# Feed-forward in straight code with fp32r weight turns, and the masked stage's first two tiles turned in its last step

### Which function is being tuned?

```python
x = x + _L0_attn_ref(_layernorm(x), ...)                  # attention
# feed-forward; dq1, dq2, dq3 are w1, w2, w3 rounded to 4-bit codes per block of 64; 1376 hidden columns
gate = jnp.einsum('bsd,hd->bsh', xn, dq1)
up = jnp.einsum('bsd,hd->bsh', xn, dq2)
x = x + jnp.einsum('bsh,dh->bsd', jax.nn.silu(gate) * up, dq3)
# masked stage: weight with 32x32 blocks struck out where the block's mask sums to 0
x = x + jnp.einsum('bsk,nk->bsn', _layernorm(x), w_masked)
# last stage: 64 experts of rank 16, the best 16 of each row weighted by a softmax
scores = xf @ Wr.T
...
h = jnp.einsum('nd,krd->nkr', xf, A)
x = x + jnp.einsum('nkr,kdr->nd', h * G[:, :, None], B) * SCALING
```

### Which lines change?

- The feed-forward loop is written out in straight code on the four engines that had it.
- The feed-forward's weights are loaded into fp32r tiles and turned against an fp32r identity, which ScalarE writes once.
- The mask's row sums move from VectorE's step 0 into its step 1, the matmul of the block sums from behind step 0 to behind step 1, and TensorE waits for their reading only in step 2, ahead of the first use of their bank.
- The first two tiles of the masked stage are normalized, turned and split inside step 10, and TensorE turns them ahead of the last down products. The tiles and semaphores for that are shared by both stages.
- In the masked stage the square root and the inversion of the second half of its norm move from t = 4 to t = 5, those of the next norm from t = 12 to t = 13.

```diff
-        xn = sb("f_xn", [P, 2, D], F32)
+        xn = e_xn
...
+        ident_r = sb("f_ident_r", [P, P], F32R)
-        g_raw, u_raw = sb("f_g_raw", [P, D], F32), sb("f_u_raw", [P, D], F32)
-        d_raw = sb("f_d_raw", [P, KD, P], F32)
-        wT_hi, wT_lo = sb("f_wT_hi", [P, 3, D], F32R), sb("f_wT_lo", [P, 3, D], F32R)
+        g_raw, u_raw = sb("f_g_raw", [P, D], F32R), sb("f_u_raw", [P, D], F32R)
+        d_raw = sb("f_d_raw", [P, KD, P], F32R)
...
                     for c in range(KD):
-                        mm = pe.transpose(ps[:, W_BANK[k], c * P:(c + 1) * P], raw[:, c, :], ident[:, :])
+                        mm = pe.transpose(ps[:, W_BANK[k], c * P:(c + 1) * P].bitcast(F32R), raw[:, c, :], ident_r[:, :])
                     mm.then_inc(wT_full, 1)
...
                     for k, bank, full in ((0, BANK_G + c % 2, g_full), (1, BANK_U + c % 2, u_full)):
+                        if j == 2 and bank == BANK_SUMS:
+                            pe.wait_ge(m_keep_ready, 1)
                         if c >= 2:
...
                     mm.then_inc(mT_full, 1)
+
+                def transpose_normed(u):
+                    pe.wait_ge(e_xn_ready, u + 1)
+                    pe.wait_ge(mT_ready, u + 1)
+                    for k in range(KD):
+                        mm = pe.transpose(ps[:, M_BANK[u], k * P:(k + 1) * P], e_xn[:, u, k * P:(k + 1) * P], ident[:, :])
+                    mm.then_inc(e_xT_full, 1)
...
+                pe.wait_ge(ident_done, 1)
                 for k in range(3):
...
                 whole(0)
+                whole(1)
                 pe.wait_ge(m_ones_ready, 1 + P // MASK_BLOCK)
                 pe.wait_ge(m_rows_ready, 1)
-                pe.wait_ge(h_done, NC)
                 pe.matmul(ps[:, BANK_SUMS, 0:KD * MB], m_ones[:, :], m_rows[:, :, :].rearrange("p k b -> p (k b)"),
                           start=True, stop=True).then_inc(m_sums_full, 1)
-                pe.wait_ge(m_keep_ready, 1)
-                with pe.Fori(1, LAST) as j:
+                for j in range(2, LAST):
                     whole(j)
...
                 transpose_masked(3)
+                transpose_normed(0)
+                transpose_normed(1)
                 down(LAST, NC - 1)
...
+                def normalize_normed(u):
+                    norm3.normalize(act, nc, e_xn[:, u, :], x, u).then_inc(e_xn_ready, 1)
+
+                def split_normed(u):
+                    act.wait_ge(e_xT_full, u + 1)
+                    nc.scalar.copy(wT_hi[:, u, :], ps[:, M_BANK[u], :]).then_inc(e_xT_hi_done, 1)
+
                 def split_masked(k):
...
+                nc.scalar.copy(ident_r[:, :], ident[:, :]).then_inc(ident_done, 1)
                 norm.square_root(act, nc, 0)
...
                     split_w(1, k)
-                with act.Fori(1, LAST) as j:
+                for j in range(1, LAST):
                     chunk(j, 0)
...
                 split_masked(2)
+                normalize_normed(0)
                 split_masked(3)
+                normalize_normed(1)
+                act.wait_ge(u_full, NC * FJ)
+                split_normed(0)
+                split_normed(1)
...
                 chunk(0, 3)
-                v.wait_ge(m_cast, 1)
-                nc.vector.tensor_reduce(m_rows[:, :, :], m_f[:, :, :].rearrange("p k (b e) -> p k b e", e=MASK_BLOCK),
-                                        AX_X, ALU.add).then_inc(m_rows_ready, 1)
                 rest(0)
-                v.wait_ge(m_sums_full, 1)
-                nc.vector.tensor_scalar(m_keep[:, :, :].rearrange("p k b -> p (k b)"),
-                                        ps[:, BANK_SUMS, 0:KD * MB], 0.0, None, ALU.is_gt).then_inc(m_keep_ready, 1)
-                with v.Fori(1, LAST) as j:
+                for j in range(1, LAST):
                     chunk(j, 0)
...
                             add(j, c - 1)
+                        if j == 1 and c == 2:
+                            v.wait_ge(m_cast, 1)
+                            nc.vector.tensor_reduce(m_rows[:, :, :], m_f[:, :, :].rearrange("p k (b e) -> p k b e", e=MASK_BLOCK),
+                                                    AX_X, ALU.add).then_inc(m_rows_ready, 1)
                     rest(j)
+                    if j == 1:
+                        v.wait_ge(m_sums_full, 1)
+                        nc.vector.tensor_scalar(m_keep[:, :, :].rearrange("p k b -> p (k b)"),
+                                                ps[:, BANK_SUMS, 0:KD * MB], 0.0, None, ALU.is_gt).then_inc(m_keep_ready, 1)
                 chunk(LAST, 0)
...
                 split_masked(3)
+                for u in range(2):
+                    v.wait_ge(e_xT_hi_done, u + 1)
+                    nc.vector.tensor_tensor(wT_lo[:, u, :], ps[:, M_BANK[u], :], wT_hi[:, u, :].bitcast(F32),
+                                            ALU.subtract).then_inc(e_xT_ready, 1)
                 add(LAST, 3)
...
-def phase_masked_and_lora(nc, x, ps, ident, norm3, wT_hi, wT_lo, a_raw, r_raw, lora_b, out):
+def phase_masked_and_lora(nc, x, ps, ident, norm3, wT_hi, wT_lo, a_raw, r_raw, lora_b, out, xn, xT_hi, xT_lo, e_signals):
...
-                transpose_x(0)
                 for t in range(NT - 2):
-                    transpose_x(t + 1)
+                    if t:
+                        transpose_x(t + 1)
                     if t < A_PARTS:
...
-                normalize(0)
-                normalize(1)
-                split_x(0)
                 B_FIRST = 7
                 for t in range(NT - 1):
-                    split_x(t + 1)
-                    if t == 4:
+                    if t:
+                        split_x(t + 1)
+                    if t == 5:
                         norm3.square_root(act, nc, 1)
-                    if t == 12:
+                    if t == 13:
                         norm4.square_root(act, nc, 0)
...
-                split_x(0)
                 for t in range(NT - 1):
-                    split_x(t + 1)
+                    if t:
+                        split_x(t + 1)
                     if t < A_PARTS:
...
                         norm3.variance(v, nc, 1)
-                    if t == 4:
+                    if t == 5:
                         norm3.invert(v, nc, 1)
...
                         norm4.variance(v, nc, 0)
-                    if t == 12:
+                    if t == 13:
                         norm4.invert(v, nc, 0)
...
```

More of the change, by code:

```diff
@@ L2635, in _, with phase_ffn @@
                 last_batch(KV - 1, B - 1)
-def phase_ffn(nc, x, ps, ident, dq1, dq2, dq3, weight, mask, lora_a, router, norm3, m_hi, m_lo, a_raw, r_raw, a_loaded):
+def phase_ffn(nc, x, ps, ident, dq1, dq2, dq3, weight, mask, lora_a, router, norm3, m_hi, m_lo, a_raw, r_raw, a_loaded,
+              e_xn, wT_hi, wT_lo, e_signals):
     with ExitStack() as ctx:
@@ L2666, in phase_ffn @@
         m_ones = sb("m_block_ones", [P, P], F32)
+        ident_done = sem("f_ident_done")
         xn_ready, xT_full, xT_hi_done, xT_ready = sem("f_xn_ready"), sem("f_xT_full"), sem("f_xT_hi_done"), sem("f_xT_ready")
@@ L2675, in phase_ffn @@
         m_masked, mT_full, mT_hi_done, mT_ready = sem("m_w_masked"), sem("m_wT_full"), sem("m_wT_hi_done"), sem("m_wT_ready")
+        e_xn_ready, e_xT_full, e_xT_hi_done, e_xT_ready = e_signals
         BANK_G, BANK_U, BANK_Y, Y_BANKS = 0, 2, 4, 4
@@ L2688, in load @@
                 def load(j):
-                    sp.dma_start(g_raw[:, :], dq1[bass.ds(j * P * D, P * D)].rearrange("(p d) -> p d", p=P)) \
+                    sp.dma_start(g_raw[:, :].bitcast(F32), dq1[bass.ds(j * P * D, P * D)].rearrange("(p d) -> p d", p=P)) \
                         .then_inc(loaded[0], 16)
-                    sp.dma_start(u_raw[:, :], dq2[bass.ds(j * P * D, P * D)].rearrange("(p d) -> p d", p=P)) \
+                    sp.dma_start(u_raw[:, :].bitcast(F32), dq2[bass.ds(j * P * D, P * D)].rearrange("(p d) -> p d", p=P)) \
                         .then_inc(loaded[1], 16)
-                    sp.dma_start(d_raw[:, :, :], dq3[bass.ds(j * P, D * F)]
+                    sp.dma_start(d_raw[:, :, :].bitcast(F32), dq3[bass.ds(j * P, D * F)]
                                  .rearrange("(k p c) -> p k c", p=P, c=F)[:, :, 0:P]).then_inc(loaded[2], 16)
@@ L2704, in _ @@
                 sp.dma_start(r_raw[:, :], router).then_inc(a_loaded, 16)
-                with sp.Fori(1, LAST) as j:
+                for j in range(1, LAST):
                     sp.wait_ge(wT_full, 3 * j + 3)
@@ L3051, in phase_masked_and_lora @@
         b_hi, b_lo = sb("e_b_hi", [P, NP, D], F32R), sb("e_b_lo", [P, NP, D], F32R)
-        xn = sb("e_xn", [P, 2, D], F32)
-        xT_hi, xT_lo = sb("e_xT_hi", [P, RING, D], F32R), sb("e_xT_lo", [P, RING, D], F32R)
         score = sb("e_score", [P, 3, EXPERTS], F32)
@@ L3065, in phase_masked_and_lora @@
         b_hi_done, b_ready = sem("e_b_hi_done"), sem("e_b_ready")
-        xn_ready, xT_full, xT_hi_done, xT_ready = sem("e_xn_ready"), sem("e_xT_full"), sem("e_xT_hi_done"), sem("e_xT_ready")
```

(10 more changed lines are left out.)

### What did one profiled run look like?

One profiled execution on the slowest core, in us unless ns is written; L12 is line 12 of the kernel. 1 busy time (PEld: TensorE's weight loads), 2 busy tenths in 40 slices (PEclk: granted clock), 3 DMA queues, 4 the chain that ended last, 5 costly groups with the idle time before them and its releaser, 6 DMA issues. The chain is left out here.

```text
span 2865.3 us, 44407 instructions
## 1 busy us (share of the span) xinstructions
PE 2759.3 (96%) x16426; PEld 2388.4 (83%) x16426; DVE 2007.7 (70%) x3212; ACT 1591.0 (56%) x3229; POOL 1059.3 (37%) x857
## 2 busy tenths in 40 slices
PE   5899999999999999999999999999996999998999
PEld 5788888888888888888888888888875788886998
DVE  5677787877778777777777786877775445457544
ACT  5566766666666666666666666666664111126221
POOL 3245545453555445354545544553520000003000
PEclk8999999999999999999999999999997999999999
DMA  5221313221231223222222322321213000002000
GB/s 205 81 76 45 98 49 82 81 65 50 72 88 44 76 71 91 57 68 68 65 57 68 98 47 72 75 78 53 57 20 87 22 22 22 22 11 59 16 23 23
DMA packets 116246, 176.46 MB, mean 62 GB/s; under 512 B 26001, under 2 KB 66961, under 8 KB 115921
## 3 DMA queue, kind: packets, MB, share of 16 engines
q1 hardware_dynamic: 116048, 173.85, 21.9%
HBM read 151.39 MB, written 22.42 MB: 61 GB/s over the span
## 5 line engine op out<-in xcount | busy, mean ns | idle before, releaser
L1527 ACT CAST a_pT_hi<-ps 128x512 fp32r<-128x512 f32 x576 | 330.9, 586 | 342.1 <-PE ps L863 288.7
L821 PE MATMUL ps<-a_xq,a_w_hi 128*128 128x256 f32 x1536 | 440.0, 286 | 3.4 <-DVE a_w_lo L2153 3.4
L2043 DVE TENSOR_REDUCE a_nmax<-ps 128x1 f32<-128x896 f32 (+7 forms) x512 | 383.7, 752 | 80.3 <-PE ps L853 75.1
L822 PE MATMUL ps<-a_xq,a_w_hi 128*128 128x256 f32 x1536 | 436.9, 284 | 0.0
L823 PE MATMUL ps<-a_xq,a_w_lo 128*128 128x256 f32 x1536 | 436.6, 284 | 0.0
L2053 DVE TENSOR_TENSOR a_pT_lo<-ps,a_pT_hi 128x512 fp32r<-128x512 f32 x576 | 384.4, 684 | 70.8 <-ACT a_pT_hi L1527 68.8
L576 POOL TENSOR_TENSOR a_swapped<-a_swapped,a_sin 128x512 f32<-128x512 f32 (+1 forms) x192 | 220.0, 1146 | 569.3 <-ACT a_swapped L1490 438.6
L821 PEld LDWEIGHTS ps<-a_xq,a_w_hi 128*128 128x128 f32 x1536 | 296.3, 193 | 10.7 <-issue 3.5
L603 POOL TENSOR_TENSOR a_oT_lo<-a_o_raw,a_oT_hi 128x512 fp32r<-128x512 f32 x128 | 177.0, 1383 | 338.8 <-ACT a_oT_hi L1535 338.8
L852 PE MATMUL ps<-a_kT_lo,a_qT_hi 128*128 128x512 f32 (+5 forms) x768 | 301.3, 392 | 0.0
L822 PEld LDWEIGHTS ps<-a_xq,a_w_hi 128*128 128x128 f32 x1536 | 296.4, 193 | 4.9
(11 more groups left out here) (210 smaller groups left out, 6594.9 us busy)
## 6 DMA issues: line engine op xcount, KB each, us to landing
a_xq<-xT_scratch SPq DMA_DIRECT2D x62, 1024.0 KB, 7.2
a_scale_row<-inv_scratch SPq DMA_DIRECT2D x128, 256.0 KB, 4.6
q_raw<-in_L_ffn_w_dram SPq DMA_DIRECT2D x48, 192.0 KB, 6.8
dq_scratch<-q_deq SPq DMA_DIRECT2D x96, 96.0 KB, 3.4
a_w_raw<-in_L_attn_wq_dram SPq DMA_DIRECT2D x14, 512.0 KB
resid<-in_L_attn_x_dram SPq DMA_DIRECT2D x4, 1024.0 KB, 9.5
a_wo_raw<-in_L_attn_wo_dram SPq DMA_DIRECT2D x8, 512.0 KB, 7.3
a_w_raw<-in_L_attn_wo_dram SPq DMA_DIRECT2D x8, 512.0 KB, 6.1
```

What stands on the lines that cost most here:

```text
L821: pe.matmul(out, w_hi[:, u, k, cols], x_hi, start=k == 0, stop=False)
L822: pe.matmul(out, w_hi[:, u, k, cols], x_lo, start=False, stop=False)
L1527: nc.scalar.copy(pT_hi[:, ring_slot(t, j), :], ps[:, ring_bank(t, j), :]).then_inc(ring_hi_done, 1)
L2043: nc.vector.tensor_reduce(nmax[:, s % 2, r:r + 1], scores(s, r), mybir.AxisListType.XY, ALU.max, negate=True).then_inc(max_done, 1)
```

### How long did it take before?

| | |
|---|---|
| time, median of 3 runs | 2863.06 us (2862.28 to 2867.45) |
| the profiled execution | 2867.08 us, span 2865.3 us |
| TensorE busy | 2759.3 us (96%) |
| VectorE, ScalarE, GpSimd busy | 2007.7 (70%), 1591.0 (56%), 1059.3 us (37%) |
| mean granted TensorE clock | 0.984 |

### What was predicted before the run?

TensorE was taken to bound the feed-forward. Hand-over -7, turns -4.5, early tiles +1 and later roots -1 summed to -11.5 us, so 2851.5 us, range 2844 to 2859 us.

### Did it help?

Run time stayed within half a per cent, down by 0.22%.

| | before | after |
|---|---|---|
| time, median | 2863.60 us | 2859.03 us |
| ratio | | 0.9978 (95% interval 0.9968 to 0.9987) |
| the profiled execution | 2867.08 us, span 2865.3 us | 2860.48 us, span 2858.7 us |
| mean granted TensorE clock | 0.984 | 0.985 |

What follows compares the result with a forecast made beforehand.

Steps and rivals of the forecast that it cites:

- The hand-over: After step 0 of the feed-forward: TensorE's waits of 1.49 and 2.62 us and the low clock go, about 7 us gained.
- the other parts: Everything but the mask hand-over: weight turns, early tiles and later roots together predicted to bring 4.5 us.
- The fp32r weight turns: Feed-forward weight turns: 6.6 us saved if 132 turns reach 0.06 us, nothing if the weight load holds; 4.5 us taken.
- The two early tiles: Start of masked stage: early turns hide the 4.5 us wait but delay the last down products; 1 us lost.
- The later roots: Masked stage: 1 us saved at t = 5; at t = 13 the next norm's first tile delayed about as much as freed.
- Straight code: TensorE's feed-forward loop: it shows no cost at its turn, so straight code alone gives nothing.

Runs made afterwards that it cites:

- the one with late tiles: Kernel after with the first two tiles of the masked stage normalized, turned and split at that stage's start again; ratio 0.9973 (0.9963 to 0.9983).

### Why the prediction had the direction and the main part right, and the size wrong

The change made the kernel 0.22% faster by the ratio (medians 2863.60 and 2859.03 us); the forecast was 11.5 us, and the measured median stands at the upper end of the forecast range of 2844 to 2859 us. The cause is the mask hand-over between steps 0 and 1 of the feed-forward. Moved alone into the kernel before, it brought 7.1 us (ratio 0.9973, 0.9962 to 0.9983); put back in the kernel after, it left no gain at all (ratio 1.0001, 0.9992 to 1.0010). So the direction rests on this step alone: the other parts, forecast to bring 4.5 us, came to nothing together.

- **The hand-over, forecast at 7 us: right.** TensorE waited 1.49 us for residual sums behind VectorE's row reduction and 2.62 us for the reading of the block sums, and then worked through 15 matmuls at the low clock (6.41 us, granted 0.51). With the reduction a step later and the wait a step later still, all three are gone, and VectorE had room for the reduction. From the turn of the gate weights at the end of step 0 to that at the end of step 1 the time fell from 41.67 to 33.78 us, 0.2 us of it by the turns and 0.2 us by block sums that now stand in the next step.
- **The fp32r weight turns, forecast at 4.5 us: half of that.** The forecast put a turn between 0.11 us and the 0.06 us for 128 streamed columns, and took the 0.11 us from four fp32 turns with another turn behind them (0.43 us). That is one group of three in a step: the two that a product follows took 0.36 us in fp32 already. Measured in fp32r are 0.29 us for the first group and 0.34 and 0.29 us for the other two, and 0.22 us less for a step: 2.2 us in ten steps. The 12 turns ahead of step 0 gain nothing, because TensorE then waits for the first normalized tile anyway, 10.39 us in place of 8.73 (0.6 us of that because the tile came later).
- **The two early tiles, forecast at 1 us lost: nothing either way.** The delay of the last down products came as forecast: they start 45.7 us behind the last turn of gate weights, 40.3 us before. But the wait for the normalization only moved: 4.55 us at the start of the masked stage with the turns there, 5.26 us ahead of the last down products with the turns there, where it takes in a wait of 1.6 us for residual sums. Both orders hang on the same inversion on VectorE, and from the last turn of gate weights to the turn of the masked stage's tile 2 they take 53.79 and 53.94 us.
- **The later roots, forecast at 1 us gained: this is the step that failed, in its sign in the profiled execution.** The forecast was 1 us from the square root and inversion moved to t = 5 of the masked stage, and nothing either way from those of the next norm moved to t = 13. The pair at t = 5 did remove its 1.1 us wait. But at t = 13 ScalarE no longer stands at the root while VectorE computes the variance. It runs on to the copies that release GpSimd, and GpSimd's subtractions fall on VectorE's chain: two operations of 0.17 us took 1.52 and 1.44 us, and TensorE waited 3.2 us for a split queued behind them, then 2.9 us for the inversion. With GpSimd held back until the variance was written, those two took 0.17 us and the wait fell to 0.56 us. The collision was not new: in the kernel before the same subtractions fell on the inversion, where two operations took 1.47 us each; the later root moved it to the variance, with a split queued behind. The forecast took the inversion's delay into account, not what ScalarE would start in the time it won. With the pair back at t = 12 TensorE's waits in the stage sum to 4.4 us in place of 6.1, and the kernel was 9.2 us below the one before (ratio 0.9968, 0.9957 to 0.9979); that interval overlaps the one of the kernel after (0.9968 to 0.9987).
- **What the later roots cost is not one number.** From the turn of tile 2 to that of the second tile of the last stage it took 63.59 us in the kernel before, 65.79 us in the kernel after, and 63.2, 63.3 and 66.9 us in three variants with the same code there; 62.75 us with the pair at t = 12. The kernel after and the three variants have the same two waits within 0.3 us, and differ in the clock behind them (granted 0.86, 1.00, 1.00 and 0.81 over the 22 to 27 us around them). So against the pair at t = 12, behind whose last wait the clock fell too (0.92), the later pair cost 0.5 us where the clock stayed up, and 3 to 4 us where it fell. No run shows what decides between them. Against the kernel before, the stretch with both later pairs ranges from 0.4 us gained to 3.3 us lost, so the loss in the profiled execution is in part chance.
- **Straight code gives nothing, as forecast:** a step with fp32 turns takes 34.01 us in the loop and 34.01 us written out.

The collision between VectorE and GpSimd is what the Trainium skill describes in SBUF — State Buffer, section "SBUF: two separate sides": the port pair that VectorE and GpSimd share is an exclusive lock for a whole instruction; a VectorE operation with two SBUF inputs, or in a two-port mode, waits while a GpSimd operation that reads SBUF and began first holds it. The trace agrees: single operations were held 1.0 to 1.4 us longer than their 0.17 us, and two GpSimd subtractions took 3.0 us. One of those held has a single SBUF input; whether it ran in a two-port mode the trace does not show.

What stays open: by time alone the kernel after and the five variants that keep the new hand-over can't be told apart, as their intervals overlap; what the other parts cost or bring rests on the timelines, of one execution each. What decides whether the clock falls behind the same waits is not shown. The 0.7 us lost in step 0 can't be put down to the change: in three variants with the same code there it took 62.0 to 62.4 us, against 64.29 us in the kernel after and 63.56 us in the one before. In these two VectorE's first variance operation ends with GpSimd's cast of the mask (2173.16 and 2173.12 us before, 2173.77 and 2173.73 us after), and the cast, which waits for a DMA, began 0.6 us later.

### What carries over to other kernels?

A side result that TensorE must wait for can cost more than its wait: 4.1 us of waits made 7 to 8 us, with the clock behind them. Compute it where the other engine has slack, and wait for it only at the first reuse of its bank. A stall on one engine can be what keeps another quiet: before it is removed, read what that engine issues next, and on whose operations that falls.

### What did the runs show of the hardware that was not expected?

- Waits of the same length do not always cost the clock: behind 3.2 and 2.9 us the granted clock of the stretch was 0.86, behind 3.2 and 3.1 us in another variant 1.00. That is 2.5 us of difference between executions with the same waits. In step 0 it is the same: from the turn of its first tiles on, with the same code and the same waits, 51.42 us at 0.83 in the kernel after and 49.08 us at 0.87 in the one with late tiles.
- An fp32r turn against an identity took 0.07 us in a row of turns (0.29 us for four), more than the 0.06 us that 128 columns of a product stream in (0.23 us for 512), and less than the 0.11 us of an fp32 turn.
- VectorE operations on 12 numbers a partition were held for about the rest of a GpSimd subtraction, up to nine times their own 0.17 us. Operations on 512 numbers a partition with one input in PSUM kept their 0.7 us beside the same subtractions.
